# The FFN's input rows transposed by SBUF to SBUF transfers in place of TensorE, with eight PSUM banks for Wo

## What was changed

Each chunk's `xb` goes to `act` by one transposing transfer from SBUF to SBUF, issued by SyncE once the chunk's Wo groups are done and its `xb` is written. TensorE's transposes, ScalarE's copies and the identity matrix go. Wo cycles through all eight PSUM banks where it had six. FFN unit 0 waits for the transfers of chunks 0 to 3, unit 4 for those of chunks 4 to 7; ScalarE waits for the transfer of chunk c - 2 before it writes the `xb` buffer again. Unit 1 no longer has the last chunk's transposes behind it.

```diff
...
@@ -185,6 +185,12 @@
                 sy.wait_ge(s_y2, 16)
             sy.dma_start(acc[:, ci * D:(ci + 1) * D],
                          x_loc[ci * 128:(ci + 1) * 128, :]).then_inc(d_xr[ci], 16)
+
+        for c in range(NCH):
+            sy.wait_ge(s_wo, 4 * (c + 1))
+            sy.wait_ge(s_xb, c + 1)
+            sy.dma_start_transpose(AP(act, c * D, [[NCH * D, 128], [128, KT], [1, 128]]),
+                                   xb[:, (c % 2) * D:(c % 2 + 1) * D]).then_inc(d_tr[c], 16)
         for ci in range(NCH):
             sy.wait_ge(s_on1, ci + 1)
             sy.dma_start(out_loc[ci * 128:(ci + 1) * 128, 0:D // 2],
@@ -222,11 +228,7 @@
         g.memset(epsc[:, :], EPS).then_inc(s_iota, 1)
         for i in range(2, 9):
             startup(i)
-        g.memset(ones[:, :], 1.0)
-        g.memset(ident[:, :], 1.0).then_inc(s_iota, 1)
-        g.wait_ge(s_iota, 2)
-        g.affine_select(ident[:, :], ident[:, :], [[1, 128]], ALU.is_equal, 0.0,
-                        base=0, channel_multiplier=-1).then_inc(s_ident, 1)
+        g.memset(ones[:, :], 1.0).then_inc(s_iota, 1)
         for i in range(4):
             panel(i)
         for c in range(4):
@@ -359,25 +361,10 @@
 
 
         def wo_mm(ci, n, k):
-            return t.matmul(P[(4 * ci + n) % 6][:, :],
+            return t.matmul(P[(4 * ci + n) % 8][:, :],
                             act[:, ci * D + k * 128:ci * D + (k + 1) * 128],
                             wo_s[:, k * D + n * 512:k * D + (n + 1) * 512],
                             start=(k == 0), stop=(k == KT - 1))
-
-        def transposes(c):
-            for hf in range(2):
-                if c == 0:
-                    t.wait_ge(s_ident, 1)
-                    t.wait_ge(s_mu, 2)
-                    t.wait_ge(s_var, 2)
-                else:
-                    t.wait_ge(s_tev, 2 * (c - 1) + hf + 1)
-                t.wait_ge(s_xb, c + 1)
-                tb = P[6 + hf][:, :].bitcast(BF16)
-                for j in range(8):
-                    off = (c % 2) * D + (hf * 8 + j) * 128
-                    mm = t.transpose(tb[:, j * 128:(j + 1) * 128], xb[:, off:off + 128], ident[:, :])
-                mm.then_inc(s_tr, 1)
 
         t.wait_ge(d_wo, 16 * KT)
         for n in range(4):
@@ -391,12 +378,14 @@
         for ci in range(1, NCH):
             for n in range(4):
                 idx = 4 * ci + n
-                if idx >= 6:
-                    t.wait_ge(s_wev, idx - 5)
+                if idx >= 8:
+                    t.wait_ge(s_wev, idx - 7)
+                elif idx == 6:
+                    t.wait_ge(s_mu, 2)
+                    t.wait_ge(s_var, 2)
                 for k in range(KT):
                     mm = wo_mm(ci, n, k)
                 mm.then_inc(s_wo, 1)
-            transposes(ci - 1)
 
 
         def unit(u):
@@ -404,12 +393,11 @@
             off = (j % GURING) * 2 * D
             gb, ub = P[u % 2], P[2 + u % 2]
             t.wait_ge(d_gu[j % GURING], 16 * (j // GURING + 1))
-            if u == 0:
-                t.wait_ge(s_tev, 8)
-            if u == 4:
-                t.wait_ge(s_tev, 16)
+            if u == 0 or u == 4:
+                for c in range(u, u + 4):
+                    t.wait_ge(d_tr[c], 16)
             if u < 2:
-                t.wait_ge(s_wev, 31 + u)
+                t.wait_ge(s_wev, 25 + u)
             else:
                 t.wait_ge(s_fsil, u - 1)
             for k in range(KT):
@@ -437,8 +425,6 @@
                 for e in range(2):
                     u = 2 * (w * WP + jj) + e
                     unit(u)
-                    if u == 1:
-                        transposes(NCH - 1)
                 if w == 0:
                     continue
                 for pc in range(4 * jj, 4 * jj + 4):
@@ -566,15 +551,9 @@
                           bias=epsc[:, 0:1]).then_inc(s_std2, 1)
             sc.wait_ge(s_nm2, c + 1)
             if c >= 2:
-                sc.wait_ge(s_tr, 2 * (c - 2) + 2)
+                sc.wait_ge(d_tr[c - 2], 16)
             sc.activation(xb[:, (c % 2) * D:(c % 2 + 1) * D], acc[:, c * D:(c + 1) * D], AF.Identity,
                           scale=rn[:, m:m + 1], bias=rn[:, m + 1:m + 2]).then_inc(s_xb, 1)
-
-        def transposed(c):
-            for hf in range(2):
-                sc.wait_ge(s_tr, 2 * c + hf + 1)
-                sc.activation(act[:, c * D + hf * 1024:c * D + (hf + 1) * 1024],
-                              P[6 + hf][:, :].bitcast(BF16), AF.Copy).then_inc(s_tev, 1)
 
         def ffn_silu(u):
             sc.wait_ge(s_gate, u + 1)
@@ -585,13 +564,7 @@
 
         for c in range(NCH):
             ln2(c)
-            if c < NCH - 1:
-                sc.wait_ge(s_wo, 4 * (c + 1))
-                transposed(c)
-        ffn_silu(0)
-        ffn_silu(1)
-        transposed(NCH - 1)
-        for u in range(2, 2 * NPAIR):
+        for u in range(2 * NPAIR):
             ffn_silu(u)
 
 
@@ -706,7 +679,7 @@
                 idx = 4 * ci + n
                 sl = acc[:, ci * D + n * 512:ci * D + (n + 1) * 512]
                 v.wait_ge(s_wo, idx + 1)
-                v.tensor_add(sl, P[idx % 6][:, :], sl).then_inc(s_wev, 1)
+                v.tensor_add(sl, P[idx % 8][:, :], sl).then_inc(s_wev, 1)
                 v.wait_ge(s_wev, idx + 1)
                 v.bn_stats(bns[:, m * 24 + n * 6:m * 24 + n * 6 + 6], sl).then_inc(s_bn, 1)
             v.wait_ge(s_bn, 4 * ci + 4)
```

More of the change, by code:

```diff
@@ L108, in build_program @@
     junk = at("junk", [128, 2 * NT], F32, nc.sbuf_base - 4 * KB)
-    ident = small("ident", [128, 128], BF16)
     ones = small("ones", [128, 128], F32)
@@ L145, in build_program @@
     d_xr = [sem(f"d_xr{i}") for i in range(NCH)]
+    d_tr = [sem(f"d_tr{i}") for i in range(NCH)]
     d_gu = [sem(f"d_gu{i}") for i in range(GURING)]
@@ L150, in build_program @@
     s_grp, s_z, s_lst, s_wo = sem("s_grp"), sem("s_z"), sem("s_lst"), sem("s_wo")
-    s_tr, s_gate, s_up, s_dn = sem("s_tr"), sem("s_gate"), sem("s_up"), sem("s_dn")
-    s_iota, s_ident = sem("s_iota"), sem("s_ident")
+    s_gate, s_up, s_dn = sem("s_gate"), sem("s_up"), sem("s_dn")
+    s_iota = sem("s_iota")
     s_lam, s_ll, s_wexp, s_qev, s_col = sem("s_lam"), sem("s_ll"), sem("s_wexp"), sem("s_qev"), sem("s_col")
     s_sq, s_mu, s_std, s_aff, s_gsil = sem("s_sq"), sem("s_mu"), sem("s_std"), sem("s_aff"), sem("s_gsil")
-    s_std2, s_xb, s_tev, s_fsil = sem("s_std2"), sem("s_xb"), sem("s_tev"), sem("s_fsil")
+    s_std2, s_xb, s_fsil = sem("s_std2"), sem("s_xb"), sem("s_fsil")
     s_fsq, s_fstd, s_on2 = sem("s_fsq"), sem("s_fstd"), sem("s_on2")
```

## The program it belongs to

```python
q = (x @ Wq).reshape(B, S, H, Dh)
v = (x @ Wv).reshape(B, S, H, Dh)
lam = sigmoid(beta)                       # one decay per head
states[t] = lam * states[t - 1] + v[t]    # lax.scan over the sequence
y = (q * states).reshape(B, S, D)
y = layernorm(y) * ln_g + ln_b
y = y * silu(x @ Wg)
x = layernorm(x + y @ Wo)                 # rows of 2048
gate, up = split(x @ w_gate_up.T, 2)
x = layernorm(x + (silu(gate) * up) @ w_down.T)
```

## Baseline

| | |
|---|---|
| time, median of 3 runs | 1822.37 us (1820.91 to 1922.32) |
| the profiled execution | 1820.04 us, span of its slowest core 1818.4 us |
| spans of the 8 cores | 1815.1 to 1818.4 us |
| granted TensorE clock | 0.997 to 0.999 of full speed |
| busy, share of the span | PE 98%, PEld 45%, DVE 28%, ACT 13%, POOL 5% |
| chain that ended last | PE 94%, DMA 4%, POOL 1% |

### Its profile

The page is one execution under the profiler, slowest core; times in us unless marked ns, Lnnn a source line. Parts: engine busy times, 40 slices in busy tenths (PEclk is TensorE's granted clock), DMA queues, the critical chain, the costliest instruction groups (busy, mean ns, idle before and its releaser), DMA issues.

```text
span 1818.4 us, 21052 instructions; the slowest of 8 cores (1815.1 to 1818.4 us)
## 1 busy us (share of the span) xinstructions
PE 1781.6 (98%) x8353; PEld 813.7 (45%) x8456; DVE 501.3 (28%) x721; ACT 235.5 (13%) x370; POOL 97.6 (5%) x191
## 2 busy tenths in 40 slices
PE   5999999999999999999999999999999999999998
PEld 2444444444444444444444444444444444444443
DVE  0006869545301111122111221111211112211135
ACT  0211125313300000000000000000000000000025
POOL 3111111000000000000000000000000000000000
PEclk9999999999999999999999999999999999999999
DMA  9996666190046644445554444444444444446304
GB/s 145 171 166 109 117 116 105 70 209 1 1 84 107 107 74 70 70 70 85 82 87 71 70 83 79 70 70 70 81 84 83 78 70 78 85 70 98 65 24 163
DMA packets 30335, 160.77 MB, mean 88 GB/s; under 512 B 3872, under 2 KB 4128, under 8 KB 16928
## 3 DMA queue, kind: packets, MB, share of 16 engines
q0 software_dynamic: 26208, 142.62, 46.7%
q1 hardware_dynamic: 4032, 16.80, 2.6%
HBM read 293.63 MB, written 8.39 MB: 166 GB/s over the span
## 4 chain that ended last, share of the span: by engine, by line
PE 94%; DMA 4%; POOL 1%; issue 0%; ACT 0%; DVE 0%; DVEq 0%; ACTq 0%; POOLq 0%
PE p L416 24%; PE p L425 24%; PE p L432 24%; PE p L291 14%; PE p L362 6%; DMA ring<-wpan 2%; DMA ring<-wq 2%; PE p L379 0%; POOL xT L202 0%; POOL ring L203 0%; PE p L281 0%; PE p L315 0%; PE p L357 0%; PE p L356 0%; ACT acc L615 0%
## 5 line engine op out<-in xcount | busy, mean ns | idle before, releaser
L416 PE MATMUL p<-act,gu 128*128 128x512 bf16 x2048 | 462.9, 379 | 0.0
L425 PE MATMUL p<-act,gu 128*128 128x512 bf16 x2048 | 462.9, 379 | 0.0
L432 PE MATMUL p<-wd_s,hbuf 128*128 128x512 bf16 x1924 | 426.2, 379 | 3.2
L291 PE MATMUL p<-xT,ring 128*128 128x512 bf16 x1379 | 304.7, 380 | 4.0 <-DMA ring<-wpan 2.0
L425 PEld LDWEIGHTS p<-act,gu 128*128 128x128 bf16 x2048 | 200.3, 98 | 241.7
L416 PEld LDWEIGHTS p<-act,gu 128*128 128x128 bf16 x2048 | 200.4, 98 | 241.1
L754 DVE TENSOR_TENSOR hbuf<-sil,p 128x512 bf16<-128x512 f32 x128 | 88.0, 688 | 792.1 <-PE p L425 792.1
L432 PEld LDWEIGHTS p<-wd_s,hbuf 128*128 128x128 bf16 x1984 | 194.1, 98 | 234.1
L583 ACT ACTIVATE sil<-p 128x512 f32<-128x512 f32 x128 | 76.5, 598 | 1174.5 <-PE p L416 1174.5
L740 DVE TENSOR_TENSOR acc<-acc,p 128x512 f32<-128x512 f32 x224 | 154.0, 688 | 232.4 <-PE p L432 232.4
L291 PEld LDWEIGHTS p<-xT,ring 128*128 128x128 bf16 x1408 | 138.0, 98 | 170.7 <-issue 6.7
(11 more groups left out here) (81 smaller groups left out, 449.0 us busy)
## 6 DMA issues: line engine op xcount, KB each, us to landing
gu<-wgu POOLq DMA_DIRECT2D x64, 1024.0 KB, 10.1
wd_s<-wd POOLq DMA_DIRECT2D x31, 1024.0 KB, 15.8
ring<-wpan POOLq DMA_DIRECT2D x44, 512.0 KB, 7.1
wo_s<-wo POOLq DMA_DIRECT2D x16, 512.0 KB, 9.3
acc<-x_loc SPq DMA_DIRECT2D x8, 1024.0 KB, 11.3
out_loc<-acc SPq DMA_DIRECT2D x16, 512.0 KB, 3.4
xcar<-x_car POOLq DMA_DIRECT2D x8, 512.0 KB, 42.2
xT<-x_t POOLq DMA_DIRECT2D x7, 512.0 KB, 22.0
```

The lines of the kernel that those rows point to most:

```text
L291: mm = t.matmul(P[bank_of(g)][:, :], ring[:, s * D + k * 128:s * D + (k + 1) * 128], xT[:, k * TOK + n2 * NT:k * TOK + (n2 + 1) * NT], sta ...
L416: mm = t.matmul(gb[:, :], gu[:, off + k * 128:off + (k + 1) * 128], AP(act, n2 * 4 * D + k * 128, [[NCH * D, 128], [D, 4], [1, 128]]), sta ...
L425: mm = t.matmul(ub[:, :], gu[:, off + D + k * 128:off + D + (k + 1) * 128], AP(act, n2 * 4 * D + k * 128, [[NCH * D, 128], [D, 4], [1, 128]]),
L432: return t.matmul(P[4 + q % 4][:, :], hbuf[:, hoff:hoff + 128], rhs, start=(kk == 0), stop=(kk == WP - 1))
```

## On the chip

Change in run time: -0.38%.

| | before | after |
|---|---|---|
| time, median of 7 runs | 1822.37 us | 1814.31 us |
| the profiled execution | 1820.04 us | 1814.28 us |
| span of its slowest core | 1818.4 us | 1811.8 us |

The ratio of the times is 0.9962 with a 95% interval of 0.9950 to 0.9973: the kernel became faster by 4.9 to 9.1 us, 6.9 us in the middle. The medians stand 8.1 us apart.

What follows compares the result with a forecast made beforehand. The prediction took TensorE to bound the kernel from 376 to 495 us. Eight transpose batches at 0.95 us save 7.6 us, with transfers hidden and copies worth nothing: 1822.4 - 7.6, about 1815 us, range 1808 to 1832 us.

Steps and rivals of the forecast that it cites:

- TensorE bounds this stretch, so all eight batches count: From 376 to 495 us TensorE hardly stands still, so removing eight batches of 16 transposes shortens the stretch by 7.6 us.
- TensorE stood still for 0.5 us ahead of Wo: Idle time ahead of the Wo matmuls, 376 to 495 us; eight banks could remove only a part of it.
- The size of a batch: 16 transposes on TensorE: 1.09 us of weight loads, partly covered by the matmul pipeline, estimated at 0.95 us a batch.
- The ScalarE copies and the eight banks are worth nothing: Sixteen copies free a waiting engine, worth nothing; eight banks for Wo can only remove a part of 0.5 us.
- The transfers are hidden: Eight 512 KB transfers through SyncE's queue were expected to end before FFN unit 4 needs the last, adding no time.
- 15 us each: Budget per transfer: eight, one behind the other, have 99 + 22 = 121 us before FFN unit 4.
- one deadline, unit 4: FFN unit 4 needs the last transfer; it starts 28.8 us after Wo ends, leaving about 22 us for that transfer.
- The way to the other side: Small pieces make a transfer take 23 us, eight 184 us; about 1880 us; slower by over 2% had chance 0.16.
- unit 4's wait: In the FFN, if eight transfers take 184 us, unit 4 waits 63 us for them.

## Afterwards

### Why the prediction was right

The main cause: 128 transposes (eight batches of 16) left the queue of the engine that sets the time. In the trace before each batch took 0.90 us of TensorE, 7.2 us in all, and without the transfers the kernel took 1821.78 us with these transposes and 1815.3 us without them, 6.5 us less. The change as a whole took the kernel from 1822.37 to 1814.31 us, ratio 0.9962 (0.9950 to 0.9973), so by 4.9 to 9.1 us. Predicted were 1815 us.

- *TensorE bounds this stretch, so all eight batches count.* Shown from both sides. A kernel with the transposes in place but their ScalarE copies and the transfers taken out took 1821.78 us, ratio 1.0002 to the kernel before; with the transposes out too, Wo still in six banks, it took 1815.3 us, ratio 0.9965. That TensorE stood still for 0.5 us ahead of Wo, as the prediction read, was not a wait for a bank: a kernel with eight banks shows the same 0.5 us.
- *The size of a batch.* It was put at 0.95 us, 7.6 us in all, as a bit less than the 1.09 us of weight loads and the 1.1 us up to the next matmul. How much less was a guess that came close: from the first transpose to the start of the next matmul, the slot is 0.90 us. The error of 0.4 us in the sum is less than the times can tell.
- *The ScalarE copies and the eight banks are worth nothing.* Shown for the copies: without them the ratio was 1.0002, and in the trace before ScalarE waited 65 us for TensorE ahead of them and TensorE not once for them. For the banks: six in place of eight, both without transfers, took 1815.3 us against 1815.0 us (ratios 0.9965 and 0.9951, with intervals that overlap), and the trace shows no wait of TensorE for a bank with six. With the transfers in place six banks were not run.
- *The transfers are hidden.* Shown: with none at all the kernel took 1815.0 us, ratio 0.9951 (0.9927 to 0.9975). Six of the eight land in 4.3 to 4.5 us and the second in 5.9 us, where 15 us each were to be had. The last goes out at 482.12 us and lands about 4.3 us later, 18 us before unit 4 starts at 504.32 us. The first took 24.7 us. It went out at 390.1 us, beside loads that filled the DMA engines until about 410 us; the prediction looked for idle DMA engines from 409 us on, though by its own count the first row is ready 99 us ahead of 487 us, at 388 us, where the page before shows them 9 tenths busy. It also counted one deadline, unit 4, where the double-buffered `xb` sets an earlier one: ScalarE waited 4.3 us for the first transfer and VectorE behind it 6.0 us. TensorE did not wait, as it reads the first chunk only when the FFN begins, 60 us later. A late transfer was forgiven here by slack that the prediction had not counted.
- *The way to the other side, 23 us a transfer and about 1880 us.* It did not come, since a transfer is five times faster than that. The mechanism is real: a kernel with seven plain copies in place of each transfer, about 20 us a chunk behind the first and 180 us in all, took 1880.62 us in one run. The sum of 1822.4 - 7.6 + 63 us that was made for unit 4's wait came out, unit 4 starting 65.6 us later, but the wait was spread: ScalarE's double-buffered `xb` passed it back to VectorE, to the PSUM banks, and to the FFN's first units before unit 4 was reached.

The weak place of the argument was the price of one transposing transfer, as the prediction said itself. No row before had one, and the plain transfers of 512 KB, 3.4 us and 11.3 us for 1,024 KB, were the only measure. The Trainium skill, page "Advanced Engine Details and Errata", section "X-Bar Transpose (TRN2)", says that transposing transfers on this chip are as fast as regular ones. The measurement differs: from SBUF to SBUF 512 KB landed in 4.3 us transposed and in 2.9 us plain. The page's rule would have led to the same forecast, as either is far under 15 us.

### What to carry to other kernels

Where TensorE is busy without a gap, moving its transposes to the DMA engines was worth their slots here, and no more: read the slot from start to start of the neighbours, here 0.90 us for 16 transposes of 128x128, not from the row's duration. Before that, work out when the last transfer is needed and divide the time by their number; here 15 us each stood against 4.3 us, and the FFN could begin on the first half of the rows. Look also at what else moves when the first one goes out: here that one took 24.7 us. A buffer that waits for a transfer (here `xb`, two deep) can carry a late transfer back to engines that never read its result, as it did to VectorE for 6.0 us, so count those waits too.

### What the runs showed of the hardware

- A transposing transfer of 512 KB from SBUF to SBUF landed in 4.3 us, a plain one in 2.9 us. The one that falls in 425 to 440 us of the changed kernel moves in packets of under 512 bytes, 2,080 in the stretch; a chunk has 2,048 pieces of 256 bytes:

```profile
DMA packets 2082, 0.55 MB, mean 37 GB/s; under 512 B 2080, under 2 KB 2080, under 8 KB 2080
```

- The first transfer out of `xb` started while loads filled the DMA engines, and it was late in both kinds: 24.7 us for the transposing one, 22.9 us for the plain copy, where most of the others took 4.3 and 2.9 us. Some of these loads were issued ahead of it by the same engine, SyncE; whether the transfer waited behind them or only shared the DMA engines with them, no run separates. The issuing instruction of the transposing one took 20.3 us, that of the plain one 0.5 us.
- The granted clock fell where TensorE stood still. In the run with seven plain copies it was 0.72 on the mean of 510 to 560 us, between the levels of 2.4 GHz (1.00) and 1.2 GHz, where TensorE was busy for 18.9 of the 50 us and had waited for 22.2 us in one piece, and 1.00 from 376 to 440 us and again from 600 us, where it was busy throughout. The first gate group behind that wait took 5.68 us, the next groups 3.62 us. The stretches below are in us: PE busy, then the other engines, granted clock, DMA share, GB/s.

```profile
376.00:440.00 64.00, 64.00 (x299) 28.92 (x297) 26.55 (x44) 8.45 (x7) 0.00 (x0) 1.00 0.76 208
...
510.00:560.00 50.00, 18.91 (x78) 7.78 (x76) 11.09 (x17) 8.04 (x8) 0.00 (x0) 0.72 0.47 189
...
600.00:660.00 60.00, 60.00 (x280) 27.19 (x278) 5.79 (x9) 5.37 (x9) 3.65 (x7) 1.00 0.63 116
```
